# Splitting the value products of the late cross-attention steps in two halves

## The diff under test

Behind the last step that is self (`behind` 0 to 3) and behind step 4, `weigh` stays one whole block after the fourth score. For the seven steps 5 to 11, `weigh` is called twice, with `part` 0 after the second score of the step and `part` 1 after the fourth; each takes 256 of the 512 columns. `weigh` had the argument before, with nobody that used it. Since the lag is two steps, these calls stand in steps 7 to 11 and in steps 0 and 1 of the next group. The last two steps of the last group are still weighed whole, behind the loop.

```diff
                     behind = (step - LAG) % STEPS
-                    if i == GH - 1 and (step >= LAG or prev):
+                    whole = behind <= KS
+                    if i % 2 and (step >= LAG or prev) and not (whole and i == 1):
+                        part = None if whole else i // 2
                         if step >= LAG:
-                            weigh(n, behind, slot)
+                            weigh(n, behind, slot, part)
                         else:
-                            weigh(n - 1, behind, 1 - slot)
+                            weigh(n - 1, behind, 1 - slot, part)
```

## What the kernel has to compute

```python
# B = 4, T = 512 queries, TC = 1024 context rows, C = 256, H = 16 heads of D = 16
q, k, v = heads(xn @ Wq + bq), heads(xn @ Wk + bk), heads(xn @ Wv + bv)
y = softmax(where(causal, q k^T * scale, -inf)) @ v
qc, kc, vc = heads(xn @ Wcq + bcq), heads(ctx @ Wck + bck), heads(ctx @ Wcv + bcv)
y = y + softmax(qc kc^T * scale) @ vc
x = x + (y @ Wp + bp)
# then layernorm, a router that picks 2 of 8 experts, gelu(gate0) * gate1, linear_w, and x = x + ...
```

## Where the time went without the edit

| | before |
|---|---|
| time, median of 3 runs | 1006.71 us |
| the profiled execution, its own time | 1010.67 us |
| its span (first to last instruction) | 1008.9 us |
| mean granted TensorE clock | 0.938 |
| TensorE matmul busy | 919.1 us (91%) |
| VectorE busy | 628.9 us (62%) |
| ScalarE busy | 478.0 us (47%) |
| `weigh` (line 909), busy over the program | 191.9 us |
| VectorE maxima (line 684), busy over the program | 428.7 us |

### Its profile

One profiled execution on the slowest core, in us unless ns is written; L12 is line 12 of the kernel. 1 busy time (PEld: TensorE's weight loads), 2 busy tenths in 40 slices (PEclk: granted clock), 3 DMA queues, 4 the chain that ended last, 5 costly groups with the idle time before them and its releaser, 6 DMA issues. The chain is left out here.

```text
span 1008.9 us, 16713 instructions
## 1 busy us (share of the span) xinstructions
PE 919.1 (91%) x5163; PEld 478.1 (47%) x5164; DVE 628.9 (62%) x1257; ACT 478.0 (47%) x1006; POOL 277.3 (27%) x494
## 2 busy tenths in 40 slices
PE   6899999999999999999999999957658999999994
PEld 3455444444344444444444444326654666665662
DVE  5657777878788889888888798207651223323321
ACT  3522166767676777776767677752202111111110
POOL 7000022123212221222122212213003554554542
PEclk9999969999999999999999999878558999999997
DMA  8699833254335442553345324014101222232221
GB/s 291 214 311 295 312 130 70 75 131 94 70 93 116 95 102 68 130 115 66 99 94 119 81 69 114 2 59 155 63 0 32 47 47 42 42 47 47 42 46 17
DMA packets 65012, 101.99 MB, mean 101 GB/s; under 512 B 12048, under 2 KB 39440, under 8 KB 63920
## 3 DMA queue, kind: packets, MB, share of 16 engines
q1 hardware_dynamic: 55184, 90.09, 32.5%
q0 software_dynamic: 9760, 11.05, 6.8%
HBM read 63.72 MB, written 36.83 MB: 100 GB/s over the span
## 5 line engine op out<-in xcount | busy, mean ns | idle before, releaser
L684 DVE TENSOR_REDUCE neg_max<-ps_max 128x1 f32<-128x512 f32 (+3 forms) x768 | 428.7, 617 | 60.5 <-PE ps_max L785 32.8
L634 ACT ACTIVATE probs<-ps_bank 128x512 f32<-128x512 f32 (+3 forms) x768 | 363.4, 552 | 147.2 <-PE ps_bank L892 91.8
L791 PE MATMUL ps_max<-k_cross,q_cross 48*128 48x512 f32 x512 | 207.4, 467 | 12.7 <-DVE neg_max L684 1.3
L909 PE MATMUL ps_sum<-probs,values 128*32 128x512 f32 (+3 forms) x1536 | 191.9, 574 | 0.1
L892 PE MATMUL ps_bank<-q_cross,k_cross 50*128 50x512 f32 x512 | 170.8, 445 | 0.9 <-issue 0.6
L1588 PE MATMUL ps_gate<-w_gate,xT_e 128*128 x312 | 150.3, 605 | 1.1 <-ACT xT_e L1545 1.1
L892 PEld LDWEIGHTS ps_bank<-q_cross,k_cross 50*128 50x128 f32 x512 | 86.1, 190 | 92.1 <-ACT probs L634 70.0
L791 PEld LDWEIGHTS ps_max<-k_cross,q_cross 48*128 48x128 f32 x512 | 88.0, 188 | 77.7 <-DVE neg_max L684 65.9
L1548 ACT ACTIVATE gelu<-ps_gate 128x512 f32<-128x512 f32 x39 | 23.3, 597 | 182.5 <-PE ps_gate L1588 182.5
L1566 DVE TENSOR_SCALAR y_out<-ps_y,slot_weight 128x256 f32<-128x256 f32 x39 | 18.9, 484 | 123.5 <-PE ps_y L1604 123.5
L776 PE MATMUL ps_max<-k_self,q_self 48*128 48x128 f32 (+3 forms) x256 | 83.5, 378 | 6.2 <-DVE neg_max L684 2.8
(11 more groups left out here) (206 smaller groups left out, 952.9 us busy)
## 6 DMA issues: line engine op xcount, KB each, us to landing
k_cross<-scr_kc SPq DMA_DIRECT2D x96, 128.0 KB, 4.6
w_gate<-in_gating_w SPq DMA_DIRECT2D x8, 1024.0 KB, 4.6
q_self<-scr_q SPq DMA_DIRECT2D x96, 64.0 KB, 2.2
k_self<-scr_k SPq DMA_DIRECT2D x96, 64.0 KB, 2.2
q_cross<-scr_qc SPq DMA_DIRECT2D x96, 64.0 KB, 2.2
values_in<-scr_v SPq DMA_DIRECT2D x16, 384.0 KB, 6.5
scr_kc<-w_gate SPq DMA_DIRECT2D x8, 512.0 KB, 5.7
scr_kc<-w_down SPq DMA_DIRECT2D x8, 512.0 KB, 6.0
```

The source lines that it names most:

```text
L634: act.activation(probs[step % PROBS][:, head_at(step, i), off:T], bank("score", n, step * GH + i)[:, off:T], ACT.Exp, scale=SCALE)\
L684: dve.tensor_reduce(neg_max[kind][:, c, at:at + 1], scores, AX.X, ALU.max, negate=True).then_inc(max_done, 1)
L791: pe.matmul(take_max_bank("unit", n, u, c)[:, :], rounded(q_cross[n % 2][rows, h % LH, t * P:(t + 1) * P]), rounded(k_cross[n % 2][rows, h ...
L909: ins = pe.matmul(ps_sum[h * VW:(h + 1) * VW, cols], values[slot][:, step, h * VW:(h + 1) * VW], probs[step % PROBS][:, h, cols], start=fi ...
```

## Measured

Slower: a run takes 2.4% more time than it did.

The changed kernel takes 1035.65 us (median of 4 runs, 1032.25 to 1049.98), the kernel before 1010.05 us on the same measure: a ratio of 1.024, with an interval of 1.016 to 1.032. It is slower. An execution over 1.5% above the fastest of the same kernel (as that of 1049.98 us) counts as a slower state of the chip and is left out of every ratio here, and so is the trace of run e1, which was such a one. The profiled execution took 1033.58 us with a span of 1031.9 us, 23.0 us more than the span before.

What follows compares the result with a forecast made beforehand. It took VectorE's 2.48 us of maxima per cross step as the floor. A gain of 1.5 us a group over 15 groups, 22 us, less 1 to 1.5 us in the last, gave about 20 us: 987 us, range 975 to 1002.

Steps and rivals of the forecast that it cites:

- TensorE and VectorE take turns: Cross steps: neither engine is full; in 2.73 us VectorE idles 0.25 us and TensorE waits 0.55 us.
- a half moved between the scores fills TensorE's wait: Split cross steps: half of the 1.07 us block moves into TensorE's 0.55 us wait, leaving VectorE's 2.48 us as floor.
- 0.25 was the bound given: Steps 7 to 11: each gives back at most VectorE's idle of 0.25 us.
- 1.1 was predicted: Split steps 7 to 11 together: about 1.1 us given back per group.
- not 0.64: Cross steps: cost of one half block, 0.64 us, so two cost at most 1.28 us against 1.07.
- not 1.18: Cross steps: the rest of a step beside the block, 1.73 us without its 0.55 us wait, is 1.18 us.
- halves in steps 0 and 1 of a group give 0.2 us each: Steps 0 and 1, before the starved self units: half blocks give 0.1 to 0.3 us each, taken as 0.2.
- 1.5 was predicted: Whole group: gain of 1.5 us from steps 7 to 11 and steps 0 and 1.
- The step that failed: All groups with the gain: 1.5 us a group for 15 groups makes 22 us.
- The prediction's way to the slower side: Split steps: extra 0.21 us each is not hidden, seven steps in 16 groups cost up to 24 us, 1030 us; slower 0.08.
- the last group pays about 1 to 1.5 us for its halves: Last group, without maxima: no gain, and seven times 0.21 us extra, taken as 1 to 1.5 us.

Runs made afterwards that it cites:

- e1: The changed kernel with the halves kept and VectorE given a small extra reduction in steps 7, 9, 10 and 11; ratio 1.014 to the kernel before.

## Afterwards

### Why the prediction was wrong: a pause before step 4, and the clock behind it

The prediction was 987 us, faster; the kernel took 1035.65 us against 1010.05, 1.024 times as long. The main cause: the quicker cross steps bring TensorE to the first cross product of the next group (step 4) before that group's loads have landed. It pauses there, 12.0 us in 14 groups where the kernel before had 0.9, and behind these pauses the chip grants TensorE its half clock: 78 us in these groups against 14. About half of the 23 us that the span grew by lies there; the other half is the last group, which ran at half clock for 27 us, and why it did is open. With a third of those loads left out and TensorE's instructions untouched, the pauses were gone, the half clock fell to 17 us, the last group kept its full clock too, and the kernel took 995.55 us, 0.980 of the kernel before (0.974 to 0.987).

The account, from the first scores of the groups in the traces. Of the 16 groups, counted from 0, the groups 1 to 14 took 468.8 us before and 480.5 us after. With the changed order, full clock and no pause a group takes 31.69 us (measured in the run with fewer loads), before 33.00: the change is worth 14 x 1.31 = 18.3 us. The pauses took back 12.0 us, the half clock 480.5 - 443.7 - 12.0 = 24.8 us (an estimate, as what is left over), where half clock and pauses had cost 6.8 us before. In sum 11.7 us lost. The last group took 40.6 us and not 29.4, with 27 us of half clock; the rest of the span is +1.4 us behind the attention and -1.4 us ahead of it.

Point by point:

- That in the cross steps TensorE and VectorE take turns, and that a half moved between the scores fills TensorE's wait, was right. A cross step went from 2.73 to 2.46 us, 0.27 us where 0.25 was the bound given, and the five split cross steps of a group together gave back 1.3 us where 1.1 was predicted. That the 2.46 us came out to the hundredth is luck: a half took 0.57 us from start to start and not 0.64, and the four scores took 1.32 us and not 1.18.
- That halves in steps 0 and 1 of a group give 0.2 us each was wrong: they took 2.85 and 2.65 us, before 2.85 and 2.67. The full-clock gain was 1.31 us a group where 1.5 was predicted, so the sum was nearly right up to here.
- The step that failed is the one that multiplied this gain by 15 groups. It took for granted that whoever feeds the next steps has slack. From the last read of the cross buffers to the first use of their next content TensorE needed 12.0 us before, and the loads need 11 to 12.5 us. The change shortens just this stretch to 10.9 us. It does so at its start: from the last cross score to the first score of the next group TensorE took 1.93 us before and 0.90 us after, since it now makes half a block there and not a whole one (0.4 us) and no longer waits there for VectorE (0.6 us). Steps 0 to 3 took 11.06 us before and 11.05 us where nothing was waited for. So the gain ran into the loads. The other runs bear it out: where the stretch would be 11.5 us long, with whole blocks and a much lighter VectorE, the pauses were 5.8 us in sum, and where it would be 11.7 us, 1.6 us.
- The clock was not in the sum at all: the forecast put it at nothing without a reason, and it cost an estimated 24.8 us in the 14 groups. The prediction's way to the slower side, that the extra 0.21 us of each split block stays visible and makes it 1030 us, did not happen in these groups: the split steps were quicker. That its 1030 us lie near the measured time is chance.
- That the last group pays about 1 to 1.5 us for its halves was nearly right at full clock: with fewer loads and the same halves it took 28.8 us, against 27.2 us in a run with whole blocks there and 26.8 us in one with the halves together, all three at full clock. So the halves cost 1.6 to 2.0 us. What the forecast had not in it is the half clock: at 27 us of it the same group took 40.6 us, 11.2 us more than before.

The tie between pause and clock holds beyond the changed kernel. In the traces of the ten kernels compared, all 18 half-clock stretches of 6.8 us or more in groups 1 to 14 began during a pause of 0.72 us or more before step 4, or within 2.7 us of its end; the four kernels with no pause over 0.5 us had none. Stretches of 3.4 us came 6.1 to 6.9 us after step 4 had begun, with a pause and without, so those are not the pause's doing.

Three other readings of the lost clock were tried and fell. Not the pace: with whole blocks and a lighter VectorE the cross steps were as quick (2.47 us) and there was no half clock in groups 1 to 14 (972.43 us). Not a TensorE without waits: steps of 2.26 us gave 20 us of it (968.0 us). Not the order of TensorE's work alone: the changed kernel with a lighter VectorE had 20 us (990.64 us). This last run had pauses as long as the changed kernel's, so the pause does not suffice. There TensorE's weight loads waited 0.02 us a group for VectorE in steps 4 to 6, in the changed kernel 1.5 us; that these waits complete what the pause begins fits the runs but was not isolated. Nor was the pause isolated from the smaller volume of loads in the run that ended it.

So the clock did not fall by too much work: in the runs with the shortest cross steps (2.26 to 2.47 us with whole blocks) and in the one without pauses the granted clock was 0.98 to 1.00 in groups 1 to 14, in the changed kernel 0.92. By the Trainium skill ("TensorE: Matmul & The Clock Gate", Part 1, "What's actually happening") the reduced clock is the resting state and activity is what lifts it. The traces agree.

What stays open: why the last group lost 27 us to the half clock in the traces of all three kernels that had halves between the scores there together with pauses in the groups before, and not in the one without pauses, although no pause stands in the last group itself; and which pauses bring the half clock down, since one of 0.72 us was followed by 10.2 us of it and one of 0.73 us by none.

### What to carry to other kernels

Before shortening a stretch, look for the transfer that was started at its beginning and is waited for at its end: measure from the first issue to the use (here 12.0 us) against the time from the first issue to the last landing (11 to 12.5 us). If they match, the loads are on the path already, only hidden, and the gain stops there. And read the granted clock group by group: in one group here a new pause of 0.98 us had another 3.3 us of loss behind it. So the first thing to look for at a fallen clock is a new wait of TensorE, not too much work.

### What the runs showed of the hardware

- In the changed kernel 8 of 11 pauses of TensorE of 0.72 to 1.56 us were followed, 0.5 to 2.7 us after they ended, by 6.8 to 10.2 us at half clock; three pauses of 0.3 to 0.45 us were not. By the account above, an estimate, 78 us of half clock cost 24.8 us of time; that VectorE and ScalarE bound part of it is the likely reason.
- In the last group the half clock, once it came, lasted 27 us in three kernels with halves between the scores and 3 to 7 us in the three with whole blocks throughout; in four others, one of them with halves between the scores, it did not come. Two scores and a half took 2.15 us there (662.70 to 664.86 in the kernel after), against 3.0 us for four scores and a whole block (652.33 to 655.34 before): 4.3 us a step and not 3.0.
- Two halves of 256 columns in a row take 1.00 us from start to start, as one block of 512; a half between scores takes 0.57 us. So two halves apart cost 0.14 us more than two in a row; the extra comes with the additional change from one kind of product to the other.
- Transfers of the same queue were issued 0.35 to 0.48 us apart for the 64 KB and the 128 KB ones alike, but in 8 of the 14 groups one or more gaps were longer, up to 1.6 us; the group with the longest pause (1.56 us) had one of 1.6 us. Issuing the twelve is about half of the way from the first issue to the last landing.
